# Mixture-of-experts part of an attention and FFN block: all tokens' inputs held at once, five row slots, loads reordered, the projection bias added among the expert tiles

## The chip, the cores and the metric

The kernel runs on one core of a Trainium2 chip. The metric is the device time in microseconds (us) of one execution of the whole program. Times of the kernel before: 2683.24, 2677.79 and 2677.63 us; the median is 2677.79 us.

## The reference

A batch of 4 x 512 tokens with 512 features goes through cross attention (16 heads, context of 1601 rows), is added to itself, and then goes through an FFN of eight experts with two experts per token. The second part, which the change is about:

```python
x = x + xattn(layernorm(x), ctx_512, ...)
z = layernorm(x)
# _L0_ffn_ref(z):
logits = z @ router_w + router_b                     # 8 experts
topk_vals, topk_idx = jax.lax.top_k(logits, 2)
full_w = sum(one_hot(topk_idx, 8) * softmax(topk_vals)[..., None], axis=-2)
h = einsum('td,edf->etf', z, expert_w) + expert_b[:, None, :]
combined = einsum('etf,te->tf', silu(h), full_w)
out = combined @ proj_w + proj_b
y = z + out
x = x + norm_w * y / sqrt(mean(y * y) + 1e-6)
```

## The kernel before

All matrix products are made of float32 values split in a high and a low part, with three products in TensorE (PE) in place of one (`split_product`, L1352). Five instruction streams, one for each engine and one for SP's DMA queue, run in the order in which the code writes them, and wait for each other by semaphores (`wait_ge`). Nothing else orders the work: a wait holds back everything behind it in its stream.

The function `attention` (L109) handles four batches and stores each batch's result x1 to a scratch tensor in device memory. At its end SP issues the early inputs of the second part: the x1 rows of the first 8 of 16 token tiles (`x8`), small tables, and the weights of the eight experts, 1 MB each (L323 to L325).

The function `experts` (L1139) has four stages. A token tile is 128 tokens by 512 features.

*Routing.* In groups of four tiles VectorE (DVE) takes the layer norm's statistics (`z_stats`, L1556), ScalarE (ACT) takes a square root and norms the tiles in place (`z_norm`), PE transposes each (`turn_z`), ACT and DVE split the transposed tile in high and low (`z_high`, `z_low`), and PE multiplies with the router's weights (`route`). Between these, ACT, DVE and POOL split the expert weights (`weights_high`, `weights_low`). The normed tiles z are stored to `z_dram`. POOL adds the projection bias to each normed tile (`plus`, L1295), and SP stores the sum to `plus_dram` (`store_plus`, L1238). The buffer `x8` holds 8 tiles; groups 2 and 3 are loaded into the halves of groups 0 and 1:

```python
for g in range(4):                                        # L1243, SP
    sp.wait_ge(s["z_ready"], 4 * g + 4)
    sp.dma_start(z_rows[...4 * g...], half(g))            # store z
    for n in range(4 * g, 4 * g + 4):
        store_plus(n)                                     # waits for POOL
    if g < 2:
        ... wait for that store and for PE's transposes
        sp.dma_start(half(g), x1_dram[:, 4*g+8:4*g+12, :])
```

*Sort.* DVE chooses two experts per token (`choose`, L1601) and computes with two small products on PE the place of each token in a list sorted by expert, padded to 39 tiles of 128 (L1610 to L1665). `token_of` says which token stands in each place, `expert_of` which expert a tile has, `place_of` where a token's two results are. SP then loads the experts' biases, broadcast to all partitions (`eb`, L1255).

*Expert tiles.* For each of 39 tiles POOL issues an indirect DMA that gathers rows of z (`gather`, L1314, four slots), PE transposes (`turn_rows`) and multiplies with the expert's weights (`hidden`), DVE adds the expert's bias (`bias`), ACT applies silu, SP stores to `h_dram` (L1268).

*Projection.* For each of 16 token tiles POOL gathers the two rows of results per token into one of three slots (`fetch`, L1327), ACT scales one (`scale_rows`), DVE combines both (`combine`, L1692), PE transposes and multiplies with the projection, DVE adds the stored sum of z and bias (`add_residual`, L1701), ACT squares and takes roots, DVE scales (`finish`, L1712), POOL adds x1 (`residual`, L1335), SP stores the output and reloads the buffers for tile n+3 (`load_residual`, L1258). POOL's order here is `fetch(n + 3)`, then `residual(n)`.

Of the kernel before, what the change touches and what calls it, by code (L numbers as in the profile page):

```python
# [21 lines left out]
P = 128  # L22
# [25 lines left out]
ROUND = 1.5 * 2.0 ** 23  # L48

# [31 lines left out]
def build(nc, x, kv, w_first, w_keys, w_fold, router_w, router_b, expert_w, expert_b, proj_w,  # L81
          proj_b, norm_w, rope_q, rope_k, iota, out):
    with ExitStack() as ctx:
# [15 lines left out]
        for e in (3, 0, 4, 1, 5, 2, 6, 7):  # L99
            expert_inputs.append((early["ew"][:, e * KD:(e + 1) * KD, :], expert_w[e], weights_in[e]))  # L100
# [3 lines left out]
        with ExitStack() as mem:  # L104
            experts(nc, mem, sem, x1_dram, x1_stored, early, experts_in, weights_in, proj_w, expert_b,
                    everyone(norm_w), out)
# [1032 lines left out]
def experts(nc, mem, sem, x1_dram, x1_stored, early, experts_in, weights_in, proj_w, expert_b, norm_w, out):  # L1139
# [15 lines left out]
    zin = [sb(f"zin{i}", [P, D]) for i in range(4)]  # L1155
    with ExitStack() as shared:
        token = over(shared, "token", [P, 2, NT, TAU], F32R)
    h = [sb(f"h{i}", [P, D]) for i in range(3)]
# [15 lines left out]
    with ExitStack() as shared:  # L1174
        here = [over(shared, f"here{i}", [P, 4, P], F32R) for i in (0, 1)]
        logits, level, rest = (over(shared, name, [P, NT, E]) for name in ("logits", "level", "rest"))
        hot = over(shared, "hot", [P, 2, E, NT])
        either, reach, offset = (over(shared, name, [P, E, NT]) for name in ("either", "reach", "offset"))
        placed = over(shared, "placed", [P, 2, E, NT])
        below = over(shared, "below", [P, TAU, E])  # L1180
        over_tile = over(shared, "over_tile", [P, E, NT])
# [6 lines left out]
    chain = sb("chain", [P, E, NT])  # L1188
# [20 lines left out]
        half_in2 half_in3 z_var z_std z_bias z_ready z_stored z_turned z_hi z_lo plus_ready  # L1209
        plus_stored0 plus_stored1 routed dve_step gap_ready ratio_ready weights_ready chosen counted  # L1210
        tiles_ready places_ready here_ready here_used tokens_ready eb_in
        zin_in0 zin_in1 zin_in2 zin_in3 t_turned t_hi t_lo hid_ready hid_added h_ready
        h_stored0 h_stored1 h_stored2 rows_in0 rows_in1 rows_in2 scaled comb_ready c_turned c_hi c_lo projected
        plus_in0 plus_in1 plus_in2 res_in0 res_in1 res_in2 y_ready squared ms_ready rms_ready
        fin_ready out_ready out_stored0 out_stored1 out_stored2""".split()
# [3 lines left out]

    SPLIT = (3, 0, 4, 1, 5, 2, 6, 7)  # L1220
# [567 lines left out]
```

## Time and profile before

The profile is one profiled execution: its own time is 2684.79 us and the span from the first to the last instruction 2683.1 us.

| engine | busy us | share of the span |
|---|---|---|
| PE, matmul | 2397.2 | 89% |
| DVE | 1998.5 | 74% |
| ACT | 1624.2 | 61% |
| POOL | 912.5 | 34% |

The busy share is a mean over stages with different limits, and the granted TensorE clock over the span is 0.937 of full speed. The profile's row of the clock in 40 slices reads 0.9 and above for attention, then 5, 6, 9, 8, 6, 8 tenths for the last six slices. A stage has to be read by itself: its window, its waits, its timeline.

### The profile page before, as it was taken

The page shows a single profiled execution, that of the slowest core. Times are in us where ns is not written, and L with a number is a line of the kernel's source. Part 1 is how long each engine was busy: PE and PEld are TensorE (multiplying, and loading weights), DVE is VectorE, ACT ScalarE, POOL GpSimd, SP SyncE. Part 2 cuts the span into 40 slices and gives each one's busy share as a digit, 9 for nine tenths or more (in the row PEclk, how much of TensorE's full clock was granted, in tenths as well). Part 3 has the DMA queues.
Part 4 walks back from the last instruction along what each step waited for, and adds up shares of the span by engine and source line. Part 5 has one row for each costly group of instructions (what it writes and reads, how often), then busy time and mean ns, then how long its engine had stood idle before and what let it go on. Part 6 is the DMA issues. An engine that isn't in the chain of part 4 may idle for free. (4 is left out here: it accounts for less than half of the span.)

```text
span 2683.1 us, 45555 instructions
## 1 busy us (share of the span) xinstructions
PE 2397.2 (89%) x14696; PEld 2147.0 (80%) x14696; DVE 1998.5 (74%) x3984; ACT 1624.2 (61%) x4177; POOL 912.5 (34%) x742
## 2 busy tenths in 40 slices
PE   5999999988999999879999999799999997459754
PEld 4899899966999999858999998679999996448643
DVE  5888888877888888768888888778888886354322
ACT  3666676646777767647767767467677765323321
POOL 1333333312344433114433333133333331433222
PEclk8999999998999999979999999899999999569868
DMA  3222222122222222122222221222222215335443
GB/s 124 65 65 65 65 65 65 47 82 64 65 56 55 55 57 58 60 65 55 55 57 60 55 61 45 79 55 56 60 56 58 55 48 217 108 116 189 128 130 121
DMA packets 113791, 204.08 MB, mean 76 GB/s; under 512 B 15572, under 2 KB 58968, under 8 KB 111512
## 3 DMA queue, kind: packets, MB, share of 16 engines
q1 hardware_dynamic: 107304, 178.34, 22.7%
q0 software_dynamic: 5680, 18.62, 2.4%
q10 hardware_dynamic: 576, 4.19, 0.4%
q8 instruction: 127, 2.08, 0.3%
q14 instruction: 104, 0.85, 0.1%
HBM read 123.96 MB, written 31.20 MB: 58 GB/s over the span
## 5 line engine op out<-in xcount | busy, mean ns | idle before, releaser
L673 ACT ACTIVATE eT_hi<-turn_bank 128x512 fp32r<-128x512 f32 (+1 forms) x1024 | 485.0, 513 | 307.0 <-PE turn_bank L483 303.6
L864 DVE TENSOR_TENSOR eT_lo<-turn_bank,eT_hi 128x512 fp32r<-128x512 f32 (+1 forms) x1024 | 570.2, 583 | 121.3 <-ACT eT_hi L673 118.6
L983 DVE TENSOR_REDUCE mx<-score_bank 128x1 f32<-128x402 f32 (+1 forms) x1024 | 554.0, 566 | 100.0 <-PE score_bank L468 99.4
L745 ACT ACTIVATE e<-score_bank,nmax 128x402 f32<-128x402 f32 (+1 forms) x1024 | 591.2, 594 | 11.6 <-DVE nmax L988 11.6
L483 PE MATMUL turn_bank<-ident,e 128*128 128x128 f32 (+1 forms) x3328 | 465.4, 273 | 14.6 <-DVE eT_lo L864 13.5
L467 PE MATMUL score_bank<-kr,qc_hi 128*128 128x402 f32 (+1 forms) x1024 | 402.4, 393 | 31.1 <-ACT e L745 11.1
L483 PEld LDWEIGHTS turn_bank<-ident,e 128*128 128x128 f32 (+1 forms) x3328 | 389.0, 140 | 46.4 <-issue 11.0
L335 POOL TENSOR_TENSOR wr_lo<-wr_in,wr_hi 128x768 fp32r<-128x768 f32 x64 | 118.2, 1847 | 841.5 <-ACT wr_hi L673 841.5
L468 PE MATMUL score_bank<-kr,qc_lo 128*128 128x402 f32 (+1 forms) x1024 | 356.2, 348 | 0.0
L355 POOL TENSOR_TENSOR straight<-straight,turned_q 128x512 f32<-128x512 f32 x180 | 230.3, 1293 | 216.4 <-DVE turned_q L874 216.4
L335 POOL TENSOR_TENSOR qr_lo<-straight,qr_hi 128x512 fp32r<-128x512 f32 x188 | 241.2, 1298 | 68.2 <-ACT qr_hi L673 66.7
L467 PEld LDWEIGHTS score_bank<-kr,qc_hi 128*128 128x128 f32 x1024 | 195.9, 191 | 70.2 <-ACT e L745 36.1
L504 PEld LDWEIGHTS ctx_bank<-eT_hi,kvl_hi 128*128 128x128 f32 (+1 forms) x1664 | 216.2, 191 | 17.2 <-DVE eT_lo L864 6.7
L504 PE MATMUL ctx_bank<-eT_hi,kvl_hi 128*128 128x256 f32 (+1 forms) x1664 | 221.8, 284 | 8.2 <-DVE eT_lo L864 8.2
L504 PE MATMUL ctx_bank<-eT_lo,kvl_hi 128*128 128x256 f32 (+1 forms) x1664 | 220.5, 283 | 0.0
L504 PEld LDWEIGHTS ctx_bank<-eT_lo,kvl_hi 128*128 128x128 f32 (+1 forms) x1664 | 216.2, 191 | 5.1
L504 PE MATMUL ctx_bank<-eT_hi,kvl_lo 128*128 128x256 f32 (+1 forms) x1664 | 217.6, 281 | 0.0
L504 PEld LDWEIGHTS ctx_bank<-eT_hi,kvl_lo 128*128 128x128 f32 (+1 forms) x1664 | 213.3, 189 | 0.0
L745 ACT ACTIVATION_READ_ACCUMULATOR e<-score_bank,nmax 128x1 f32 x1024 | 211.4, 206 | 0.0
L468 PEld LDWEIGHTS score_bank<-kr,qc_lo 128*128 128x128 f32 x1024 | 197.4, 193 | 8.2 <-issue 3.6
L930 DVE SCALAR_TENSOR_TENSOR x<-turn_bank,recip,x 128x512 f32<-128x512 f32 x256 | 180.4, 745 | 8.1 <-PE turn_bank L399 6.1
L673 ACT ACTIVATE qr_hi<-straight 128x512 fp32r<-128x512 f32 x192 | 121.1, 631 | 63.4 <-POOL straight L355 56.0
(207 smaller groups left out, 4246.3 us busy)
## 6 DMA issues: line engine op xcount, KB each, us to landing
wr_in<-in_w_first SPq DMA_DIRECT2D x64, 384.0 KB, 3.5
kr<-new_keys_hi SPq DMA_DIRECT2D x168, 100.5 KB, 2.2
kr<-new_keys_lo SPq DMA_DIRECT2D x168, 100.5 KB, 2.2
wq_in<-in_w_first SPq DMA_DIRECT2D x64, 256.0 KB, 2.7
wo_in<-wo_scratch SPq DMA_DIRECT2D x48, 256.0 KB, 2.7
h_scratch<-h SPq DMA_DIRECT2D x39, 256.0 KB, 2.0
early_ew<-in_expert_w SPq DMA_DIRECT2D x8, 1024.0 KB, 16.9
kr<-new_keys_hi SPq DMA_DIRECT2D x56, 99.0 KB, 2.2
```

The source lines that it names most:

```text
L335: return nc.gpsimd.tensor_tensor(out, full, f32(high), ALU.subtract)
L355: nc.gpsimd.tensor_tensor(straight[:, m, :], straight[:, m, :], turned_q[:, m, :], ALU.add).then_inc(rope_sum, 1)
L467: nc.tensor.matmul(score_bank[:, c, 0:width], q[0], k, start=True, stop=False)
L468: nc.tensor.matmul(score_bank[:, c, 0:width], q[1], k, start=False, stop=True).then_inc(scores_ready, 1)
L483: mm = nc.tensor.transpose(turn_bank[g % 2][0:rows, i, :], e32[:, lt * P:lt * P + rows], ident[:])
L504: mm = nc.tensor.matmul(out, kvl[kp][0:rows, lt, :], eT[half][ep][0:rows, lt, :], start=(part == 0 and lt == 0), stop=(part == 2 and lt == ...
L673: return nc.scalar.activation(out, in_, ACT.Copy)
L745: nc.scalar.activation(e32[:, lo:lo + width], score_bank[:, c, 0:width], ACT.Exp, bias=nmax[:, at.p, t:t + 1], accum_out=sums[:, at.p, t, ...
L864: return nc.vector.tensor_tensor(out, full, f32(high), ALU.subtract)
L930: nc.vector.scalar_tensor_tensor(x1[:, j, :], out, recip[:, p, j:j + 1], x1[:, j, :], ALU.mult, ALU.add).then_inc(op_done, 1)
L983: nc.vector.tensor_reduce(mx[:, c:c + 1], score_bank[:, c, 0:CHUNKS[c][2]], AX.X, ALU.max).then_inc(max_part, 1)
```

## The change

Groups 2 and 3 of the token tiles get a buffer of their own (`x8_late`) and are loaded at the start of `experts`, followed by the weights of the last four experts in the order of use, which `attention` no longer loads. The tables of the sort move into the memory of `x8`, so DVE waits for the first two stores of z ahead of the sort. The bias sums leave the routing stage: SP reads each normed tile back from `z_dram` during the expert tiles, POOL adds the bias between two gathers, SP stores the sum. The experts' biases are loaded after routing. Three operations for `expert_of` stand behind `token_of`. The gathered result rows have five slots. Every third residual is added by DVE. Both reloads of a residual slot share a semaphore. The diff, cut to its core:

```diff
-        for e in (3, 0, 4, 1, 5, 2, 6, 7):
+        for e in SPLIT[:4]:
             expert_inputs.append((early["ew"][:, e * KD:(e + 1) * KD, :], expert_w[e], weights_in[e]))
...
-        rows = [[over(shared, f"rows{k}_{i}", [P, D]) for k in (0, 1)] for i in range(3)]
+        rows = [[over(shared, f"rows{k}_{i}", [P, D]) for k in (0, 1)] for i in range(5)]
...
+        x8_late = over(shared, "x8_late", [P, 8, D])
...
-    half = lambda g: x8[:, g % 2 * 4:g % 2 * 4 + 4, :]
-    tile_at = lambda n: x8[:, n % 8, :]
+    four_of = lambda g: (x8 if g < 2 else x8_late)[:, g % 2 * 4:g % 2 * 4 + 4, :]
+    tile_at = lambda n: four_of(n // 4)[:, n % 4, :]
...
+    added = lambda n: ("dve_out", n // 3 + 1) if n % 3 == 2 else ("pool_out", n - n // 3 + 1)
...
             sp.wait_ge(x1_stored, 16 * B)
+            for g in (2, 3):
+                sp.dma_start(four_of(g), x1_dram[:, 4 * g:4 * g + 4, :]).then_inc(s[f"late_in{g}"], 16)
+            for e in SPLIT[4:]:
+                sp.dma_start(whole_weights(e), expert_w[e]).then_inc(weights_in[e], 16)
             sp.dma_start(pw_in[:], proj_w).then_inc(s["pw_in"], 16)
             sp.dma_start(nw[:], norm_w).then_inc(s["nw_in"], 16)
...
+            for g in range(4):
+                sp.wait_ge(s["z_ready"], 4 * g + 4)
+                sp.dma_start(z_rows[:, 4 * g:4 * g + 4, :], four_of(g)).then_inc(s[f"z_stored{g // 2}"], 16)
+            sp.wait_ge(s["z_stored1"], 16 * 2)
+            sp.wait_ge(s["z_turned"], NT)
+            for e in range(E):
+                sp.dma_start(eb[:, e, :], ...).then_inc(s["eb_in"], 16)
...
+            def load_residual(n):
+                if n >= 3:
+                    sp.wait_ge(s["y_ready"], n - 2)
+                sp.dma_start(z_plus[n % 3][:], plus_dram[:, n, :]).then_inc(s[f"res_in{n % 3}"], 16)
+                if n >= 3:
+                    sp.wait_ge(s[f"out_stored{n % 3}"], 16 * (n // 3))
+                sp.dma_start(x_res[n % 3][:], x1_dram[:, n, :]).then_inc(s[f"res_in{n % 3}"], 16)
+
+            def fetch_normed(n):
+                if n >= 2:
+                    sp.wait_ge(s[f"plus_stored{n % 2}"], 16 * (n // 2))
+                sp.dma_start(z_plus[n % 2][:], z_rows[:, n, :]).then_inc(s[f"z_back{n % 2}"], 16)
...
             for t in range(TILES):
                 sp.wait_ge(s["h_ready"], t + 1)
                 sp.dma_start(h_dram[t * P:(t + 1) * P, :], h[t % 3][:]).then_inc(s[f"h_stored{t % 3}"], 16)
-                if t == 4:
-                    for p in (0, 1):
-                        sp.wait_ge(s[f"plus_stored{p}"], 16 * (NT // 2))
+                if t % 2 == 0 and t // 2 < NT:
+                    if t >= 2:
+                        store_plus(t // 2 - 1)
+                    fetch_normed(t // 2)
+                if t == 2 * NT:
+                    store_plus(NT - 1)
+                if t == TILES - 4:
+                    for i in (0, 1):
+                        sp.wait_ge(s[f"plus_stored{i}"], 16 * (NT // 2))
                     for n in range(3):
                         load_residual(n)
...
             def plus(n):
-                pool.wait_ge(s["z_ready"], n + 1)
-                if n >= 2:
-                    pool.wait_ge(s[f"plus_stored{n % 2}"], 16 * (n // 2))
-                nc.gpsimd.tensor_tensor(z_plus[n % 2][:], tile_at(n), pb[:], ALU.add).then_inc(s["plus_ready"], 1)
+                pool.wait_ge(s[f"z_back{n % 2}"], 16 * (n // 2 + 1))
+                nc.gpsimd.tensor_tensor(z_plus[n % 2][:], z_plus[n % 2][:], pb[:], ALU.add).then_inc(s["plus_ready"], 1)
...
             for t in range(TILES):
                 gather(t)
+                if t % 2 == 0 and 6 <= t < 6 + 2 * NT:
+                    plus(t // 2 - 3)
 
             def fetch(n):
-                if n >= 3:
-                    pool.wait_ge(s["c_turned"], n - 2)
+                if n >= 5:
+                    pool.wait_ge(s["c_turned"], n - 4)
...
             for n in range(NT):
-                if n + 3 < NT:
-                    fetch(n + 3)
-                residual(n)
+                if n + 5 < NT:
+                    fetch(n + 5)
+                if n % 3 != 2:
+                    residual(n)
...
+            dve.wait_ge(s["z_stored0"], 16 * 2)
             dve.wait_ge(s["routed"], NT)
...
+            dve.wait_ge(s["here_used"], 2 * NT // 4)
+            nc.vector.tensor_copy(token_of[:], token_bank).then_inc(s["tokens_ready"], 1)
+            step(nc.vector.tensor_tensor(below[:], ...))
+            step(nc.vector.tensor_reduce(tile_sum[:], below[:], AX.X, ALU.add))
+            nc.vector.tensor_scalar(expert_of[:], tile_sum[:], -1.0, None, ALU.add).then_inc(s["tiles_ready"], 1)
             nc.vector.tensor_copy(place_of[:], pos[:]).then_inc(s["places_ready"], 1)
...
             def add_residual(n):
                 dve.wait_ge(s["projected"], n + 1)
-                dve.wait_ge(s[f"plus_in{n % 3}"], 16 * (n // 3 + 1))
+                dve.wait_ge(s[f"res_in{n % 3}"], 32 * (n // 3 + 1))
...
+                if n % 3 == 2:
+                    dve.wait_ge(s["fin_ready"], n + 1)
+                    dve.wait_ge(s[f"res_in{n % 3}"], 32 * (n // 3 + 1))
+                    nc.vector.tensor_tensor(x_res[n % 3][:], y[n % 2][:], x_res[n % 3][:], ALU.add).then_inc(s["dve_out"], 1)
```

## Rows read from the trace of the kernel before

**Rows 1.** Busy time by stage: stretch, length, engines (instructions), clock, DMA share, GB/s.

```profile
...
2269.50:2353.50 84.00, 41.32 (x192) 39.66 (x192) 31.02 (x70) 37.68 (x47) 37.70 (x22) 0.52 0.41 143
2383.40:2395.30 11.90, 2.04 (x8) 1.43 (x8) 0.69 (x1) 0.60 (x1) 4.88 (x5) 0.50 0.81 281
2395.30:2522.00 126.70, 126.70 (x617) 103.63 (x616) 54.59 (x77) 48.80 (x78) 34.13 (x34) 0.99 0.50 162
...
2545.10:2675.60 130.50, 68.01 (x212) 51.84 (x210) 40.95 (x85) 27.02 (x69) 42.06 (x39) 0.76 0.41 130
...
```

**Rows 2.** Timeline, routing: start, us, what, [idle before <-what ended it].

```profile
...
2273.14 0.33 SPq L1235 DMA_DIRECT2D pw_in<-in_proj_w  x1
...
2298.65 1.88 DVE L1562 BATCH_NORM_STATS2 z_stats<-early_x 128x6 f32<-128x512 f32 x3 [13.62 <-DMA early_x<-x_scratch]
...
2325.31 1.88 DVE L1562 BATCH_NORM_STATS2 z_stats<-early_x 128x6 f32<-128x512 f32 x3 [11.88 <-DMA early_x<-x_scratch]
...
```

**Rows 3.** By tile, residual buffers: count: ns min/median/max, first and last start.

```profile
...
L1338 POOL TENSOR_TENSOR x_res<-y,x_res x16: 1262/1278/1296, 2545.2 to 2675.7; 128x512 f32<-128x512 f32 x16
...
```

**Rows 4.** Busy time by stage, two rounds of the last stage.

```profile
...
2580.00:2600.00 20.00, 12.00 (x32) 9.10 (x32) 5.88 (x12) 4.04 (x10) 6.37 (x6) 0.66 0.41 130
...
```

**Rows 5.** Timeline, one round of the last stage.

```profile
...
2592.48 0.72 ACT L1514 ACTIVATE rows<-rows,r_w 128x512 f32<-128x512 f32 x1 [6.04 <-DMA rows<-h_scratch,r_place_of]
...
2593.24 0.75 DVE L1694 SCALAR_TENSOR_TENSOR rows<-rows,r_w 128x512 f32<-128x512 f32 x1 [6.61 <-ACT rows L1514]
...
```

**Rows 6.** Timeline, end of routing and begin of the sort.

```profile
...
2350.70 1.90 ACT L1450 ACTIVATE ew_hi<-early_ew 128x2048 fp32r<-128x2048 f32 x1
...
2354.45 1.40 DVE L1604 TENSOR_TENSOR level<-logits,r_top 128x128 f32<-128x128 f32 x1
...
2356.94 4.54 POOL L1304 TENSOR_TENSOR ew_lo<-early_ew,ew_hi 128x2048 fp32r<-128x2048 f32 x1
...
2357.48 4.22 DVE L1608 TENSOR_TENSOR hot<-level,r_best 128x128 f32<-128x128 f32 x1
...
2363.43 0.37 DVE L1608 TENSOR_TENSOR hot<-level,r_best 128x128 f32<-128x128 f32 x1
...
```

**Rows 7.** Timeline, the sort, expert of each tile.

```profile
...
2367.29 0.49 DVE L1629 TENSOR_TENSOR below<-r_first_tile,early_iota 128x320 f32<-128x320 f32 x1
...
2368.43 0.28 DVE L1633 TENSOR_TENSOR offset<-reach,count_bank 128x128 f32<-128x128 f32 x1
...
```

**Rows 8.** Chain that ended last: start, us, what; the second gather.

```profile
...
2385.64 8.66 DMA zin<-z_scratch,r_token_of
...
```

**Rows 9.** By tile, gathered expert inputs, issue to landing.

```profile
...
DMA to landing us min/median/max: 3.2/3.6/8.7
```

**Rows 10.** Timeline, one tile of the expert stage.

```profile
...
2470.74 0.60 PE L1359 MATMUL z_bank<-ident,zin 128*128 128x128 f32 x4
...
2473.82 0.63 ACT L1500 ACTIVATE h<-h 128x512 f32<-128x512 f32 x1 [1.85 <-DVE h L1676]
...
```

**Rows 11.** DMA issues 2416 to 2440: count, KB each, median us to landing.

```profile
...
h_scratch<-h SPq DMA_DIRECT2D x8, 256.0 KB, 3.7
z_plus<-plus_scratch SPq DMA_DIRECT2D x3, 256.0 KB, 5.4
x_res<-x_scratch SPq DMA_DIRECT2D x3, 256.0 KB, 5.7
zin<-z_scratch,r_token_of POOLq DMA_INDIRECT x9, 4.7
```

**Rows 12.** Timeline, the last tile.

```profile
...
2672.76 0.68 DVE L1706 TENSOR_TENSOR y<-hid_bank,z_plus 128x512 f32<-128x512 f32 x1
...
2675.68 1.26 POOL L1338 TENSOR_TENSOR x_res<-y,x_res 128x512 f32<-128x512 f32 x1 [1.50 <-DVE y L1715]
...
```

**Rows 13.** DMA issues 2540 to 2660.

```profile
...
out_dram<-x_res SPq DMA_DIRECT2D x12, 256.0 KB, 2.1
...
x_res<-x_scratch SPq DMA_DIRECT2D x12, 256.0 KB, 4.5
...
```

More of the change, by code:

```diff
@@ L48 @@
 ROUND = 1.5 * 2.0 ** 23
+SPLIT = (3, 0, 4, 1, 5, 2, 6, 7)
 class Place:
@@ L1137, in _, with experts @@
             batches(dve, batch)
-def experts(nc, mem, sem, x1_dram, x1_stored, early, experts_in, weights_in, proj_w, expert_b, norm_w, out):
+def experts(nc, mem, sem, x1_dram, x1_stored, early, experts_in, weights_in, expert_w, proj_w, expert_b, norm_w, out):
     sb = lambda name, shape, dt=F32: mem.enter_context(nc.sbuf_tensor(name, shape, dt))
@@ L1154, in experts @@
         over(shared, "kept_x8", EARLY["x8"])
-    zin = [sb(f"zin{i}", [P, D]) for i in range(4)]
     with ExitStack() as shared:
         token = over(shared, "token", [P, 2, NT, TAU], F32R)
+        here = [over(shared, f"here{i}", [P, 4, P], F32R) for i in (0, 1)]
+        logits, level, rest = (over(shared, name, [P, NT, E]) for name in ("logits", "level", "rest"))
+        hot = over(shared, "hot", [P, 2, E, NT])
+        either, reach, offset = (over(shared, name, [P, E, NT]) for name in ("either", "reach", "offset"))
+        placed = over(shared, "placed", [P, 2, E, NT])
+        below = over(shared, "below", [P, TAU, E])
+    zin = [sb(f"zin{i}", [P, D]) for i in range(4)]
     h = [sb(f"h{i}", [P, D]) for i in range(3)]
@@ L1174, in experts @@
     with ExitStack() as shared:
[L1175 to L1181, printed above, removed]
+        x8_late = over(shared, "x8_late", [P, 8, D])
     eb = sb("eb", [P, E, D])
@@ L1304, in weights_low @@
                 nc.gpsimd.tensor_tensor(lo, whole_weights(e), f32(hi), ALU.subtract).then_inc(s["w_lo_pool"], 1)
-            shared = [e for e in SPLIT if e not in OWN]
-            for g in range(4):
-                weights_low(shared[g])
-                for n in range(4 * g, 4 * g + 4):
-                    plus(n)
-            for e in shared[4:]:
-                weights_low(e)
+            for e in SPLIT:
+                if e not in OWN:
+                    weights_low(e)
             def gather(t):
@@ L1318, in gather @@
                                              ).then_inc(s[f"zin_in{t % 4}"], 16)
-            pool.wait_ge(s["z_stored"], 16 * 4)
-            pool.wait_ge(s["plus_ready"], NT)
+            for i in (0, 1):
+                pool.wait_ge(s[f"z_stored{i}"], 16 * 2)
             pool.wait_ge(s["z_turned"], NT)
@@ L1342, in _ @@
                 pool.wait_ge(s[f"h_stored{i}"], 16 * len(range(i, TILES, 3)))
-            for n in range(3):
+            for n in range(5):
                 fetch(n)
             for n in range(NT):
-                if n + 3 < NT:
-                    fetch(n + 3)
-                residual(n)
+                if n + 5 < NT:
+                    fetch(n + 5)
+                if n % 3 != 2:
+                    residual(n)
         @block.tensor
@@ L1430, in turn_comb @@
                     pe.wait_ge(s["c_lo"], n - 1)
-                turn(z_bank[n % 2], rows[n % 3][0], s["c_turned"])
+                turn(z_bank[n % 2], rows[n % 5][0], s["c_turned"])
             def project(n):
@@ L1512, in scale_rows @@
             def scale_rows(n):
-                act.wait_ge(s[f"rows_in{n % 3}"], 32 * (n // 3 + 1))
-                nc.scalar.activation(rows[n % 3][0][:], rows[n % 3][0][:], ACT.Copy, scale=w1[:, n:n + 1]).then_inc(s["scaled"], 1)
+                act.wait_ge(s[f"rows_in{n % 5}"], 32 * (n // 5 + 1))
+                nc.scalar.activation(rows[n % 5][0][:], rows[n % 5][0][:], ACT.Copy, scale=w1[:, n:n + 1]).then_inc(s["scaled"], 1)
             def comb_high(n):
```

57 lines of the change are left out of this document (21 added, 36 removed).

## The prediction

> **What bounds the kernel now.** I read the time by stage first, then the chain of waits, then each stage's rows. The 413.6 us from 2269.5 to the end are the mixture-of-experts part, which is all that the change touches. [Rows 1] split it: 84.0 us to norm and route 16 token tiles, 29.9 us to sort them, 11.9 us to start the gathers, 126.7 us for 39 expert tiles, 23.1 us until the first output is finished, and 130.5 us from the first residual add to the last. Only the 126.7 us have a full TensorE (126.70 busy at granted clock 0.99). In the other stages no engine is full, so waits set the time.
>
> Routing: VectorE stood idle 13.62 and 11.88 us ahead of its statistics, each time until a load of x1 rows landed [rows 2]. The load goes into the buffer that has just been normed, and SP issues it behind the stores of the first four bias sums, which POOL makes after a weight split. Last stage: the 16 residual adds span 130.5 us, 8.7 us each [rows 3]; in the steady part 10 us (a stretch of 20 us holds the 32 products of two rounds, [rows 4]). ScalarE's scaling of gathered rows waited 6.04 us for the gather and VectorE's combine follows it [rows 5]. In POOL's order the gather for slot n+3 stands behind residual n-1, so gather, scale, combine, finish and add follow each other once a round.
>
> **The change part by part.** Sums go against the profiled execution: span 2683.1, its own time 2684.79, which is 7.0 above the median 2677.79 of the timed runs. I subtract the gain from the median.
>
> *Tokens in place.* The second 8 tiles get their own buffer, loaded when attention's last store is in (SP's first issue today, 2273.14, [rows 2]). Ahead of them in SP's queue stands nothing; behind them 4 MB of expert weights, 1 MB of projection weight, a norm row, then the z stores. At the 281 GB/s that the chip moved in the gather-start stage [rows 1] 1 MB takes 3.7 us, so the third group of x1 is in by about 2279, the fourth by 2283. The statistics would ask for them at 2298.65 - 13.62 = 2285.0 and, after that shift, at 2325.31 - 11.88 - 13.62 = 2299.8. Both waits go: **-25.5 us**. Next late in each group would be ScalarE's square root, which waits for the statistics as before; that is inside the rows already. If the loads shared the queues with the weights instead of going first, 7 MB would land by 2300 and 13 of the 25.5 us would stay; these are the bounds (12 to 25.5). The moved weights cost nothing in the likely case: the last of them lands after 6 MB, 22 us, by 2296; ScalarE's last split starts at 2350.70 - 25.5 = 2325.2 [rows 6]. VectorE's new wait for the first two z stores has the whole sort queued behind it: 9 MB after 2273, 34 us, is 2307, and routing ends near 2328. Free, with 21 us to spare.
>
> *Bias sums leave POOL's first stage.* In the sort VectorE's operations on two SBUF operands take long while POOL adds: the comparison in L1608 took 4.22 us and ended 0.2 us after POOL's weight split, its undisturbed repeat 0.37; L1604 took 1.40 [rows 6]. Without the bias sums POOL's last split starts when ScalarE's ends, 2352.6, and takes 4.54, to 2357.15. It still covers L1604, which then ends near 2357.4; L1606 to L1608 follow at 0.3 to 0.4 each, to 2358.4. L1608 ended at 2361.7: **-3.2 us** (0 if POOL's splits slip behind each other, 5 if the last is over before the sort and both operations take what L1608's repeat takes, 4.22 + 1.40 - 2 x 0.37; I take the value between because the split's start is a row's).
>
> *Table operations moved.* Three operations that find each tile's expert go behind the token list; 2368.43 - 2367.29 = **-1.1 us** [rows 7]. They then run beside the first gather.
>
> *Bias rows of the experts.* Their eight loads, 2 MB, are issued after routing instead of beside the first gathers. The second gather took 8.66 us to land [rows 8]; the median over the 39 is 3.6 [rows 9]. PE's first tile waits for it: 8.66 - 3.6 = **-5.0 us** (0 to 5.5, since the least is 3.2).
>
> *Bias sums between the gathers.* POOL now stands at each of the 16 sums until z is read back, with the gathers queued behind; PE waits for those. Every second tile SP adds a store and a load. One tile takes 126.7/39 = 3.25 us. A tile's silu ends 3.7 us after its product (2474.45 against the next turn at 2470.74, [rows 10]). SP then issues the h store, the sum's store and the read-back, two issues of about 0.45 (0.33 is the one in [rows 2]) ahead of the third: 4.6. Landing 3.6, as for a gather of the same bytes from the same scratch, and the add 1.28: the gather behind it starts at 9.5 and lands at 13.1. It is needed five tiles, 16.2 us, after that product: 3.1 us to spare. In the stretch where six extra loads ran beside the gathers, loads took 5.4 and gathers 4.7 us [rows 11]: 4.6 + 5.4 + 1.28 + 4.7 = 16.0, spare 0.2, and PE was full there. So **0 us**; the bounds are 0 and +16 (1 us for each of the 16 sums, if landings go past the slow ones).
>
> *Last stage.* With five slots the gather for tile n+5 stands ahead of residual n, so three rounds pass between its issue and the need for it. The 6.04 us wait [rows 5] goes. Late next are three loops.
> VectorE and ScalarE: from the add of the last tile to its residual 2675.68 - 2672.76 = 2.92 us [rows 12]; with scale 0.72 and combine 0.75 in series 4.4 a round at most. The least is VectorE's own work, 40.95/13 = 3.2 [rows 1], and a third of a residual, 3.4. Near the middle, 3.9.
> The output buffers, three slots: residual, store, reload, add. The sum now waits for both reloads on one semaphore, where before the add waited for the bias sum alone and POOL for x1. Unloaded: store 2.1 + reload 4.5 [rows 13] + 2.92 + 0.72 + 0.75 + residual 1.28 + 0.1 = 12.4 us for three rounds, 4.1 each. With the landings of [rows 11] (3.7 and 5.7): 15.2, 5.1 each.
> DMA: 5 x 256 KB a round, 1.31 MB; share 0.41 at 130 GB/s [rows 1] means 317 GB/s when full, 4.1 us. At a round of 4.1 the engines would be full and landings not the short ones. So I take 4.9, near the loaded end. POOL's own work, 42.06/13 = 3.2 us, fits. 15 rounds x 4.9 = 73.5 against 130.5: **-57.0 us**; with 3.9 it is -72, with 6.0 (a rival below) -40.5.
>
> Sum: 25.5 + 3.2 + 1.1 + 5.0 + 57.0 = 91.8. 2684.8 - 91.8 = 2593.0 by the profiled execution, 2677.8 - 91.8 = **2586** by the median.
>
> **Rivals.** *TensorE stays at its low level in the last stage.* At round 10 the granted clock averaged 0.66 with 12.00 us busy in two rounds [rows 4], 6.0 us a round, near all at 1.2 GHz; at 2.4 GHz the same 16 products take the 3.25 of the expert tiles. Then a round is 6.0, the gain 34.8 + 40.5 = 75.3, the time 2602. For it: the engine pauses in every round today and was lowered. Against it: at 4.9 a round a low engine would never pause, and it rose to 0.99 when it was full. The Trainium skill ("TensorE: Matmul & The Clock Gate", HAM oscillation) tells of loops where a wait in each pass lowers the clock in each pass; by that the time would be this rival's. The trace agrees for today's rounds, with pauses of about 4 us in ten; no run here has shown a pause of 1 to 2 us.
>
> *Gathers come 1 us late at each bias sum*, and the clock dips now and then: +16 to +25, 2602 to 2611. For it: the spare is 0.2 us with slow landings. Against it: only one read-back at a time is under way, where [rows 11] had six.
>
> *The loads of x1 don't go first*: 13 us of the first gain stay, 2599.
>
> *Slower than before.* One mechanism: POOL waiting at the bias sums starves PE in every tile of the expert stage, so that TensorE stays at the low level there. A tile then takes the 6.0 us of [rows 4]: 39 x (6.0 - 3.25) = +107, against -91.8: 2693. It decides from a read-back plus gather that lands over 2 us past the slow case. Against it: at 6.0 a tile POOL has 5 us more for each pair, so the starving feeds itself out.
>
> **How the numbers follow.** Forecast 0.66, its own range 2568 to 2596 (rounds of 3.9 to 5.4, the upper port gain). Low clock 0.12, late gathers 0.13, loads not first 0.05, slower 0.03; 0.01 for no change. Low end of the range: 34.8 + 1.8 + 72 = 108.6, 2569, a little under it 2566. High end: round 6.0 and 16 us of late gathers, 34.8 + 40.5 - 16 = 59.3, 2618. A difference under 0.2% (5.4 us) can't be told from none. Faster 0.95, same 0.02, slower 0.03.
>
> **What would show it.** Right: routing in about 58 us with no idle ahead of the statistics; L1608 under 0.5 us and L1604 near 3; the first expert tile about 35 us earlier; expert tiles still at 3.25; residuals every 4 to 5.4 us, with scaling that no longer waits for gathers, and the add waiting for the reload. Wrong: idle PE ahead of its turns in the expert stage (the bias sums), PE busy 6.0 a round at 0.5 in the last stage, or rounds still near 10 (then the gather was not the wait).

## The result and the profile after

The kernel after takes 2594.81 us (median of four runs, 2591.41 to 2597.71) against 2679.10 (2677.63 to 2683.24): a ratio of 0.9683, 95% interval 0.9665 to 0.9700, or 84.3 us less. The forecast was 2586, range 2566 to 2618. The profiled execution took 2596.24 us, its span is 2594.3.

The part that the change touches went from 413.0 to 321.5 us by the two profiles, counted from the first statistics to the end of the span. The table cuts it where one operation starts: the first `logits` operation ends routing, the copy of `token_of` ends the sort, then come the first and the last silu, the first and the last residual add.

| stretch | before | after | gained | predicted |
|---|---|---|---|---|
| routing | 83.4 | 57.7 | 25.7 | 25.5 |
| sort | 29.6 | 25.1 | 4.5 | 4.3 |
| token list to first silu | 19.7 | 15.0 | 4.7 | 5.0 |
| first to last silu | 120.1 | 122.8 | -2.7 | 0 |
| last silu to first residual add | 22.3 | 25.3 | -3.0 | 0 |
| first to last residual add | 130.5 | 68.3 | 62.2 | 57.0 |
| to the end | 7.4 | 7.3 | 0.1 | 0 |
| sum | 413.0 | 321.5 | 91.5 | 91.8 |

The sum agrees to 0.3 us, and that is luck: two of its terms came out worse by 2.7 and 3.0 us and a third better by 5.2, and these misses cancel. First, the same stretches by busy time, with the columns of [rows 1] (the fourth line is the last stage, the fifth a steady piece of it):

```profile
2272.80:2330.50 57.70, 41.32 (x192) 39.66 (x192) 30.52 (x68) 37.16 (x46) 19.48 (x8) 0.52 0.59 228
2355.60:2360.30 4.70, 0.02 (x2) 0.04 (x1) 1.86 (x8) 0.00 (x0) 2.93 (x3) 0.50 0.27 76
2360.30:2493.40 133.10, 130.47 (x624) 105.12 (x624) 55.98 (x79) 49.56 (x79) 54.94 (x53) 0.98 0.67 219
2518.70:2587.00 68.30, 48.38 (x212) 36.32 (x210) 44.93 (x90) 27.12 (x69) 33.09 (x31) 0.94 0.74 235
2540.00:2560.00 20.00, 14.86 (x68) 10.82 (x66) 13.35 (x27) 8.09 (x21) 11.93 (x11) 0.98 0.79 250
```

The reader is to compare the fourth line with the last of [rows 1]: the same 212 products, but 48.38 us of TensorE in place of 68.01, at clock 0.94 in place of 0.76. With shorter waits the granted clock was higher. In routing TensorE's 41.32 us are the same to the digit; what went is idle time. The stretch 2269.5 to 2353.5 had two idle gaps of VectorE [rows 2]; here is its first operation on the third group in the timeline after, with no gap to report:

```profile
2275.80 0.80 SPq L1238 DMA_DIRECT2D x_late<-x_scratch  x2
2276.65 2.20 SPq L1240 DMA_DIRECT2D early_ew<-in_expert_w  x4
...
2287.62 1.87 DVE L1570 BATCH_NORM_STATS2 z_stats<-x_late 128x6 f32<-128x512 f32 x3
```

The end of routing and the begin of the sort, for [rows 6], again from the timeline:

```profile
2329.66 4.49 POOL L1313 TENSOR_TENSOR ew_lo<-early_ew,ew_hi 128x2048 fp32r<-128x2048 f32 x1 [1.95 <-ACT ew_hi L1458]
...
2330.86 0.29 DVE L1622 TENSOR_TENSOR logits<-logit_bank,logits 128x128 f32<-128x128 f32 x1
2331.19 0.29 DVE L1611 TENSOR_REDUCE r_top<-logits 128x16 f32<-128x128 f32 x1
2331.51 2.79 DVE L1612 TENSOR_TENSOR level<-logits,r_top 128x128 f32<-128x128 f32 x1
...
2334.98 0.37 DVE L1616 TENSOR_TENSOR hot<-level,r_best 128x128 f32<-128x128 f32 x1
...
2336.11 0.29 DVE L1612 TENSOR_TENSOR level<-rest,r_top 128x128 f32<-128x128 f32 x1
```

As forecast, `level` ends when POOL's split ends (2334.30 and 2334.15) and `hot` takes 0.37 where it took 4.22. The second gather's landing fell from 8.66 to 3.40 us, in the chain that ended last:

```profile
2356.76 3.40 DMA zin<-z_scratch,r_token_of
```

In the last stage the waits of SP's queue show what now sets the pace (line, what it waited for, total, times, longest):

```profile
SPq L1259 <- DMA out_dram<-x_res: 41.9, 13, 4.6
```

The chain that ended last reads the same way. Over 16 us it is made of landings of output stores and the short issues between them:

```profile
2539.79 4.19 DMA out_dram<-x_res
2543.97 0.02 issue
2543.99 0.33 SPq L1259
2544.32 0.04 issue
2544.37 5.46 DMA out_dram<-x_res
2549.83 0.02 issue
2549.84 0.33 SPq L1259
2550.18 0.04 issue
2550.22 5.41 DMA out_dram<-x_res
```

SP stores output n, waits for that very store to land (the reload of its buffer for tile n+3 is next in SP's code), issues the reload at L1259, and only then can store output n+1. The landings were 2.1 us in [rows 13]; here the median over the stage is 4.2 (the first line), and in the 20 us from 2540 to 2560, at a DMA share of 0.79, it is 5.4 (the second). 4.2 and the 0.4 of issues make 4.6, and the 15 rounds of the stage take 4.55 each:

```profile
out_dram<-x_res SPq DMA_DIRECT2D x15, 256.0 KB, 4.2
out_dram<-x_res SPq DMA_DIRECT2D x4, 256.0 KB, 5.4
```

VectorE waits too: its add needs both reloads of a slot on one semaphore, and that of x1 is the later:

```profile
DVE y L1714 <- DMA x_res<-x_scratch: 12.1, 7, 2.6
```

### The profile page after: what moved, and what is told of

It is laid out like the page before. It is cut to its first block and busy times, and to the rows that moved or that the text cites. A ratio compares the mean times of both kernels' runs of the same rounds, so it can differ in the third digit from the quotient of the medians.

```text
span 2594.3 us, 45555 instructions
## 1 busy us (share of the span) xinstructions
PE 2381.6 (92%) x14696; PEld 2133.8 (82%) x14696; DVE 1998.8 (77%) x3989; ACT 1626.0 (63%) x4177; POOL 905.4 (35%) x737
## 5 line engine op out<-in xcount | busy, mean ns | idle before, releaser
L337 POOL TENSOR_TENSOR qr_lo<-straight,qr_hi 128x512 fp32r<-128x512 f32 x188 | 241.2, 1298 | 67.4 <-ACT qr_hi L675 65.9
L506 PEld LDWEIGHTS ctx_bank<-eT_hi,kvl_hi 128*128 128x128 f32 (+1 forms) x1664 | 216.8, 191 | 17.2 <-DVE eT_lo L866 6.7
```

What stands on the lines that cost most here:

```text
L337: return nc.gpsimd.tensor_tensor(out, full, f32(high), ALU.subtract)
L506: mm = nc.tensor.matmul(out, kvl[kp][0:rows, lt, :], eT[half][ep][0:rows, lt, :], start=(part == 0 and lt == 0), stop=(part == 2 and lt == ...
```

## Experiments

Each run is cut into the stretches of the table. Remarks on their resolution: three kernels whose last stage is the changed kernel's (experiments 4 and 7 and three_sums in 5) had 68.3, 68.2 and 65.9 us there against 68.3, and a fourth that only loads another tensor in it (no_bias, also in 5) had 64.9. So under 3.5 us of that stage show nothing in one profile. The stretch from the first to the last silu is far steadier where POOL does not hold TensorE up: 120.1 to 120.2 in six profiles. Where it does, with the changed kernel's order of sums, it is 122.7 to 126.8 in eight.

**1. Five slots alone, in the kernel before.** Is the slots' share of the last stage the whole of it?

```diff
-        rows = [[over(shared, f"rows{k}_{i}", [P, D]) for k in (0, 1)] for i in range(3)]
+        rows = [[over(shared, f"rows{k}_{i}", [P, D]) for k in (0, 1)] for i in range(5)]
...
-                if n + 3 < NT:
-                    fetch(n + 3)
+                if n + 5 < NT:
+                    fetch(n + 5)
...
```

> The kernel before with five row slots and nothing else of the change (all adds on POOL, two semaphores, bias sums in the routing stage). Theory (slots alone make the gain of the last stage): the span of the residual adds falls from 130.5 to 66 to 75 us, where SP's wait for each output store sets it; the whole is 55 to 64 us faster than before, routing stays at 83.4 us. Rival (the gain needs POOL's relief): 90 us or more.

Measured: 2617.89 us, ratio 0.9751 (0.9723 to 0.9780). The adds by tile, and SP's wait in the kernel before (the first line of the second view) and here:

```profile
L1338 POOL TENSOR_TENSOR x_res<-y,x_res x16: 1260/1296/1307, 2544.2 to 2607.6; 128x512 f32<-128x512 f32 x16
```

```profile
SPq L1264 <- DMA out_dram<-x_res: 16.1, 13, 1.2
...
SPq L1264 <- DMA out_dram<-x_res: 39.9, 13, 4.5
```

The residual span is 63.4 us against 130.5 [rows 3], a little under the 66 to 75 that were expected: the slots alone give 67 us, no less than the whole change gives in this stage. The whole is 68 us faster, where 55 to 64 were expected. SP's wait for its own store grows from 16.1 to 39.9 us: it comes with the shorter round, and it is there with two semaphores too, which this kernel has.

**2. Three slots, in the changed kernel.** The reverse of the first.

```diff
...
-                if n + 5 < NT:
-                    fetch(n + 5)
+                if n + 3 < NT:
+                    fetch(n + 3)
...
```

> The changed kernel with the gathered rows back in three slots (the gather for n+3 ahead of residual n), all else as changed. Theory (the slots took the gather out of the round): the span of the residual adds, 68.3 us, goes back to 105 to 130 us; not quite to 130.5, since POOL no longer makes every third add and its next gather does not wait for that one. Rival (VectorE's third of the adds, or the loads at the end of the expert stage, brought the gain): 68 to 80.

Measured: 2634.55 us, ratio 0.9813 (0.9783 to 0.9843).

```profile
L1345 POOL TENSOR_TENSOR x_res<-y,x_res x11: 1259/1282/1297, 2519.5 to 2627.0; 128x512 f32<-128x512 f32 x11
L1727 DVE TENSOR_TENSOR x_res<-y,x_res x5: 691/692/693, 2539.3 to 2623.4; 128x512 f32<-128x512 f32 x5
```

The span is 107.5, not 130.5. Taking the slots away costs 39 us; adding them to the kernel before gave 67. The likely reason is what stands ahead of a gather on POOL. Its timeline here has, in three rounds, one add with one fetch behind it and one add with two, because the third add is VectorE's; a gather then waits for POOL's adds less often. This is argued from the timeline: no run takes VectorE's third out of the kernel with three slots. By it the two parts of the change have one benefit in common, and with five slots VectorE's third buys nothing that these runs can tell (experiment 6).

**3. The two waits of the last stage, one by one and together.** The changed kernel's add waits for both reloads on one semaphore, and SP's queue waits for the store. `split_sem` gives the reload of the sum a semaphore of its own:

```diff
-                sp.dma_start(z_plus[n % 3][:], plus_dram[:, n, :]).then_inc(s[f"res_in{n % 3}"], 16)
+                sp.dma_start(z_plus[n % 3][:], plus_dram[:, n, :]).then_inc(plus_in[n % 3], 16)
...
```

> The changed kernel with one edit in the last stage: the two reloads of a residual slot count on two semaphores again, so the add on VectorE waits for the bias sum alone and only the residual add waits for x1. In the changed kernel the span from the first to the last residual add is 68.2 us. Theory A (SP's queue sets the round: it waits for each output store to land before it issues anything else, 41.9 us in 13 waits): the span stays at 66 to 69 us, because SP's order is the same. Theory B (the shared semaphore sets the round: VectorE waited 12.1 us in 7 waits for x1): the span falls by about 12 us to 56. Theory C (the DMA engines are full at a share of 0.79): stays at 68.

`sp_order` issues the reload of x1 one output later, so that SP never waits for the store that it has just issued:

```diff
-                if n + 3 < NT:
-                    load_residual(n + 3)
+                if n + 3 < NT:
+                    load_sum(n + 3)
+                if n >= 1 and n + 2 < NT:
+                    load_x1(n + 2)
...
```

> The changed kernel with one edit in the last stage: after output n SP issues the bias sum's reload for n+3 and x1's reload for n+2, one round later than before, so that the store it has to wait for has landed; the semaphore stays shared. Theory A (SP's in-order wait): SP's waits of 41.9 us go. But x1 now arrives a round later and the add waits for it, so two rounds become residual, issue 0.4, reload 4.8, add to residual 4.4, residual 1.3, 11.3 us: 5.6 a round, span 66 to 76 us; the wait moves from SP to VectorE. Theory B (shared semaphore): 68 or more. Theory C (DMA full): 68.

`both` has both edits.

> Both edits, two semaphores and the later reload of x1. Theories A and B together (two waits in series, each covers the other): neither is left, the round is VectorE's loop of 3.6 to 4.4 us, span 54 to 62 us, about 10 us less than the changed kernel in all. Theory A alone: about the same as that. Theory B alone: as the first kernel of this set. Theory C (DMA full): 68, and the DMA share stays at 0.79 with nothing gained.

Measured in one set of runs: split_sem 2585.95 us, ratio 0.9641 (0.9625 to 0.9657); sp_order 2596.16, 0.9682 (0.9666 to 0.9698); both 2583.63, 0.9637 (0.9621 to 0.9653). By the profiles the residual span is 66.4, 73.5 and 57.4 us. split_sem's 1.9 us are within what two profiles differ by. The waits tell more. With the semaphores parted SP still waits for its stores, and VectorE's add now waits for the reload of the sum, which SP issues behind that wait:

```profile
SPq L1260 <- DMA out_dram<-x_res: 41.7, 13, 5.0
...
DVE y L1715 <- DMA z_plus<-plus_scratch: 8.2, 7, 2.2
```

With SP's order changed and the semaphore still joined, SP waits for the adds, and the add waits longer, for a reload that now comes one output later (12.1 us in 7 waits in the changed kernel):

```profile
DVE y L1722 <- DMA x_res<-x_scratch: 17.1, 10, 4.2
```

With both, neither is left:

```profile
SPq L1262 <- DMA out_dram<-x_res: 0.9, 2, 0.6
```

By the profiles the two limits lie side by side: remove either one alone and the other holds the round, remove both and 10.9 us go (7.5 against the shortest like stage). For the pair that is shown: best1 in experiment 8 has 58.2 us there, and by the timed runs it is 9.5 us below three_sums (experiment 5), which differs from it in these two edits alone (0.9612, upper end 0.9628, against 0.9652, lower end 0.9635). That SP's order alone gives nothing is shown as well, since sp_order's time is the changed kernel's. That parted semaphores alone give next to nothing rests on one profile. The timed runs do not bear it out: split_sem lies only 2.3 us above both, within the intervals, where the profiles have 11.2 us between them from the first statistics to the end, and its profiled execution was the slowest of its four, that of both the fastest. What parting alone is worth stays open.

**4. Late loads.** The second 8 tiles have their own buffer, but SP loads them where the kernel before did, after the store and the transposes of an earlier group; all eight expert weights are loaded at the end of `attention` again; the bias sums stay in the expert stage.

```diff
-        for e in SPLIT[:4]:
+        for e in SPLIT:
...
-            for g in (2, 3):
-                sp.dma_start(four_of(g), x1_dram[:, 4 * g:4 * g + 4, :]).then_inc(s[f"late_in{g}"], 16)
...
+                if g < 2:
+                    sp.wait_ge(s["z_stored0"], 16 * g + 16)
+                    sp.wait_ge(s["z_turned"], 4 * g + 4)
+                    sp.dma_start(four_of(g + 2), x1_dram[:, 4 * g + 8:4 * g + 12, :]).then_inc(s[f"late_in{g + 2}"], 16)
```

> The changed kernel with the loads of the third and fourth group of x1 rows held back until the first and second group are transposed and stored, as the single buffer made it before, and with all expert weights loaded in attention as before; the bias sums stay out of the routing stage. Theory (both the buffer and the sums in SP's queue held the loads): the loads go out when the fourth and eighth tile are transposed, some 6 and 4 us earlier than in the kernel before; VectorE waits 7 to 8 us for each, and routing takes 73 us, between 57.7 and 83.4. Rival 1 (the sums in SP's queue were the whole cause): 58 to 60. Rival 2 (the buffer was): 80 or more.

Measured: 2601.61 us, ratio 0.9691 (0.9661 to 0.9721). Routing takes 66.2 us; 73 were expected, so this one missed. From the timeline:

```profile
2282.18 0.33 SPq L1247 DMA_DIRECT2D x_late<-x_scratch  x1
...
2287.50 1.88 DVE L1570 BATCH_NORM_STATS2 z_stats<-x_late 128x6 f32<-128x512 f32 x3 [4.05 <-DMA x_late<-x_scratch]
...
2306.43 1.88 DVE L1570 BATCH_NORM_STATS2 z_stats<-x_late 128x6 f32<-128x512 f32 x3 [4.15 <-DMA x_late<-x_scratch]
```

VectorE's two gaps are 4.05 and 4.15 us, in place of the 13.62 and 11.88 of [rows 2]. So with the loads late, taking the bias sums out of SP's queue and off POOL is worth 17.2 us of routing (83.4 to 66.2), and the early loads are worth another 8.5 (to 57.7). That does not split the 25.7 us by cause, since both parts bear on the same two waits. What the early loads give with the sums left in the routing stage was not run; they stand ahead of the sums in SP's queue, so they could take the whole of it. The stretch from the first to the last silu was 126.8 us here, 4.0 longer than in the changed kernel; the runs do not show why.

**5. The bias sums in the expert stage.** `three_sums` reads back into three buffers in place of two and stores a sum one step later, so that POOL comes to a sum that is already there; `no_bias` leaves the projection bias out altogether.

```diff
-                if t % 2 == 0 and 6 <= t < 6 + 2 * NT:
-                    plus(t // 2 - 3)
+                for n in range(NT):
+                    if t == min(2 * n + 9, TILES - 1):
+                        plus(n)
```

> The changed kernel with one edit in the expert stage: three buffers for the bias sums in place of two, the sum for tile n three tiles later in POOL's order (behind gather 2n+9 instead of 2n+6), its store one pair later. In the changed kernel the 39 expert tiles take 129.5 us against 126.7 before, POOL waited 52.7 us for the read-backs and PE had four short waits for gathers. Theory (POOL's wait at the sums makes some gathers late): the stage falls back to 126.7 us, 2.5 to 3 us less in all, and POOL's wait for read-backs falls under 10 us. Rival (the extra traffic of sums slows the gathers themselves): the stage stays at 129 and the gathers still land in 4.4 us or more with PE waiting.

```diff
-                if t % 2 == 0 and 6 <= t < 6 + 2 * NT:
-                    plus(t // 2 - 3)
...
-                if t % 2 == 0 and t // 2 < NT:
-                    if t >= 2:
-                        store_plus(t // 2 - 1)
-                    fetch_normed(t // 2)
```

> The changed kernel without the 16 bias sums, their read-backs and their stores: the last stage loads the normed tiles themselves, so the projection's bias is left out of the output. Theory (the sums between the gathers cost the expert stage 2.5 to 3 us and no more): from the first transpose to the last silu 133.1 falls to 130 to 131 us, as with three buffers; the last stage stays at 68. Rival (the traffic of the sums slows the stage as a whole): 128 or less.

Measured: three_sums 2589.07 us, ratio 0.9652 (0.9635 to 0.9668); no_bias 2586.55, 0.9634 (0.9598 to 0.9671). First to last silu: 120.2 and 120.1 us, as in the kernel before, where the changed kernel has 122.8. (no_bias was also expected to leave the last stage at 68; it came to 64.9.) In the changed kernel POOL's waits in this stage are:

```profile
POOL z_plus L1308 <- DMA z_plus<-z_scratch: 52.7, 16, 5.8
...
POOL zin L1322 <- PE z_bank L1367: 4.4, 1, 4.4
```

In three_sums:

```profile
POOL zin L1324 <- PE z_bank L1370: 55.4, 33, 4.4
...
POOL z_plus L1310 <- DMA z_plus<-z_scratch: 1.9, 1, 1.9
```

The same POOL that waited 52.7 us for read-backs waits 55.4 for PE to free a slot, that is, it runs ahead. And the traffic is not less. A piece of the stage in the changed kernel, one of two among the four from 2380 to 2460 in which TensorE was not full, with the columns of [rows 1]:

```profile
2440.00:2460.00 20.00, 19.31 (x96) 15.43 (x95) 7.94 (x12) 7.33 (x12) 10.69 (x11) 1.00 0.75 250
```

and in three_sums:

```profile
2380.00:2400.00 20.00, 20.00 (x100) 16.32 (x99) 9.98 (x15) 7.23 (x13) 10.93 (x10) 1.00 0.77 246
```

TensorE is full at a share of 0.77 and was not at 0.75. What cost 2.7 us was POOL standing still at a read-back with gathers queued behind it, not the 8 MB of added reads and writes. Only two of the sixteen sums did it. Here is the first; the transposes of one tile follow those of the last by 3.22 us when nothing is late:

```profile
2385.27 0.96 POOL L1322 DMA_INDIRECT zin<-z_scratch,r_token_of  x1 [0.16 <-issue]
...
2387.10 0.60 PE L1367 MATMUL z_bank<-ident,zin 128*128 128x128 f32 x4
...
2390.88 0.66 PE L1367 MATMUL z_bank<-ident,zin 128*128 128x128 f32 x4 [0.39 <-DMA zin<-z_scratch,r_token_of]
...
2394.66 0.60 PE L1367 MATMUL z_bank<-ident,zin 128*128 128x128 f32 x4
```

The gather issued at 2385.27 took 5.6 us to land. The late turn and the one behind it lost 0.6 us each. The other case is the turn at 2443.94: there the read-back ahead of the gather, issued at 2431.88, took 6.0.

**6. All residual adds on POOL**, in the changed kernel:

```diff
-    added = lambda n: ("dve_out", n // 3 + 1) if n % 3 == 2 else ("pool_out", n - n // 3 + 1)
+    added = lambda n: ("pool_out", n + 1)
```

> The changed kernel with all 16 residual adds on POOL, as before the change; five row slots, joined semaphores and load order stay. Theory (VectorE's third of the adds buys nothing and costs a little: with five row slots POOL is not what the last stage waits for, and an add on VectorE stands ahead of the next combine): the span from the first to the last residual add falls from 68.3 us to 64 to 67, because the kernel before with five slots alone needs 63.4 us and the changed kernel with parted semaphores 66.4. Rival (VectorE's third takes work off the loop): the span is 70 us or more. Everything up to the last stage as in the changed kernel.

Measured: 2591.59 us, ratio 0.9657 (0.9638 to 0.9677), span 66.2 us. That is inside the expectation and the rival's 70 is excluded, but 2.1 us are within the spread of this stage: VectorE's third is shown neither to help nor to harm.

**7. The experts' biases loaded late**, beside the first gathers, almost as before:

```diff
+            sp.wait_ge(s["here_used"], 2 * NT // 4)
+            sp.wait_ge(s["places_ready"], 1)
             for e in range(E):
```

> The changed kernel, but SP loads the eight broadcast expert biases where the kernel before did: after the last lane sum and the places, beside the first gathers. Theory (these 2 MB at the start of the gathers made the second gather land after 8.66 us): from the end of the sort to the first transpose and on to the first expert tile's products the kernel loses 4 to 5 us (start 4.7 us to about 8, second gather's landing from 3.4 to over 7 us), all else unchanged. Rival (the first gathers were faster because the expert weights and other loads are gone by then, and the biases do no harm): start stays at 4.7 to 5.2 us and the whole within 1 us.

Measured: 2591.47 us, ratio 0.9657 (0.9637 to 0.9676), which is not slower than the changed kernel: this edit is too small for the timed runs. In the stretch itself the time from the token list to the first silu is 18.0 us against 15.0, and the chain names the second gather:

```profile
2351.84 6.49 DMA zin<-z_scratch,r_token_of
```

It landed 3.1 us later than in the changed kernel (3.40), and the stretch is 3.0 longer; the start to the first transpose grew from 4.7 to 6.3, and all three figures are under what was expected (a loss of 4 to 5, a start of 8, a landing over 7). So 3.0 of the 4.7 us come from the biases' place. The edit does not restore that place wholly. In the kernel before the eight loads were issued 2.5 us ahead of the second gather, here 1.0, because `places_ready` now comes after the token list (the first two lines are of the kernel before):

```profile
2383.12 3.67 SPq L1256 DMA_DIRECT2D eb<-in_expert_b  x8
2385.64 0.94 POOL L1317 DMA_INDIRECT zin<-z_scratch,r_token_of  x1 [0.30 <-issue]
...
2350.84 3.90 SPq L1253 DMA_DIRECT2D eb<-in_expert_b  x8
2351.84 0.94 POOL L1324 DMA_INDIRECT zin<-z_scratch,r_token_of  x1 [0.30 <-issue]
```

That may be the other 1.7 us (8.66 against 6.49 in the landing); no run shows it.

**8. The mends together.** `best1` has both edits of experiment 3 and three_sums; `best_pool` has POOL make all adds besides. The diffs are those shown.

> The changed kernel with both mends of the last stage (parted semaphores of the two reloads, and SP's order by which it never waits for the store it has just issued) and with three buffers for the bias sums in the expert stage, stored one step later. Theory (the two costs are in different stages and add): expert tiles 130.6 us, span of the residual adds 57 to 58 us, the part from the first statistics to the end about 306 to 307 us, 2 to 3 us below the kernel with the two mends alone (309.2 us) and 14 to 15 below the changed kernel (321.5 us). Rival (the expert stage's gain is given back at the stage's end, where the later sums meet the last stores of h): the part stays at 309 us or more.

> The kernel with all three mends, and all 16 residual adds on POOL instead of two thirds. Theory (once no store or reload waits, VectorE's sum of work in a round is the loop, so 0.7 us less in every third round shows): the span of the residual adds is 54 to 56 us against 57 to 58. Rival (POOL becomes the loop: two gathers to issue and one add of 1.43 us in each round, each waiting for the one ahead): the span is 60 to 63 us.

Measured: best1 2579.57 us, ratio 0.9612 (0.9596 to 0.9628); best_pool 2576.04, 0.9603 (0.9586 to 0.9620). First to last silu 120.1 and 120.2, residual spans 58.2 and 55.4, the whole part 308.8 and 306.7 us. best1 misses its 306 to 307 by 2, and is only 0.4 below the 309.2 of `both`: of the 3.2 us that the third buffer gained between the silus, 2.0 went in the stretch from the last silu to the first residual add (25.1 us, 23.1 in `both`) and 0.8 in the last stage. So nearly all of the gain was given back by the profiles, as the rival said. The adds of best_pool:

```profile
L1357 POOL TENSOR_TENSOR x_res<-y,x_res x16: 1259/1295/1312, 2510.6 to 2566.0; 128x512 f32<-128x512 f32 x16
```

That is 3.7 us a round; POOL as the loop (60 to 63 us) is excluded, and the 2.8 us between the two are within the spread. Both versions are faster than the changed kernel (0.9612 and 0.9603, with upper ends of 0.9628 and 0.9620, against 0.9683 with a lower end of 0.9665). The same holds against pool_adds and late_eb, timed in the same set: both 0.9657, with lower ends of 0.9638 and 0.9637.

## Why the prediction came out as it did

*Base.* The forecast took 91.8 us off 2677.8 and said 2586; the gain by the stages is 91.5, and the time is 2594.8. The median of before moved to 2679.1 when a fourth run was added, which is 1.3. The other 7.2 us (91.5 against 84.3 by the medians) lie outside the changed part. Of these, 4.3 are where the two profiles lie in their runs: that of the kernel before was 5.7 above its median, that of the changed kernel 1.4. The rest is mainly the start, 2.7. The first statistics of the part start anywhere from 2266.4 to 2272.9 us after the span's start in the fourteen profiles, though the code ahead of them is the same but for where four of the weights are loaded; in the profile of the changed kernel it was 2272.8, in that of before 2270.1. The granted clock in that part is not one level either: in the row of the kernel before (not "0.9 and above" throughout, as said there) four of the first 34 slices read 8 or 7 tenths.

```profile
PEclk8999999998999999979999999899999999569868
```

That the runs of the changed kernel were among those with a long first part is argued from this one profile and not shown; late_eb, a stretch slower by 3 us, was timed 3.3 us below it. The prediction had the spread before its eyes, 7.0 us between the profiled execution and the median, and subtracted from the median.

*Tokens in place.* Right in size (25.7 for 25.5). The sentence on the gap named the sums' stores in SP's queue and POOL's splits ahead of them; the working then put the whole gain on the buffer and none on the sums' leaving, which experiment 4 shows to be worth 17.2 us by itself. Whether the buffer by itself is worth the whole, as the working has it, no run shows.

*Port.* `level` ends 0.15 us after POOL's split, `hot` is short: 4.5 us with the moved table operations for 4.3. The Trainium skill ("SBUF — State Buffer", SBUF: two separate sides) says that a VectorE operation with two inputs in SBUF and a GpSimd operation reading there hold one port pair in turn, each for its whole instruction. The timeline after agrees: while POOL ran, the two-input `level` took 2.79 us, but the sum of `logits` with one input in PSUM and the reduction with one input took 0.29 each.

*Bias rows of the experts.* 4.7 for 5.0, and 3.0 of it shown by experiment 7.

*Bias sums between the gathers.* Given as 0, measured +2.7. From 2380 to 2460 read-backs landed in a median of 4.2 us and gathers in 4.7, where the slow case of the working had 5.4 and 4.7; by these medians 1.4 us were to spare. The step that failed was to carry one pair of landings through for all sixteen sums: a gather of 5.6 and a read-back of 6.0 made two of them late (experiment 5). The sixteen times 1 us of the bounds did not come either.

*The end of the expert stage.* +3.0 us that the prediction did not have. SP now issues the six reloads for the first three outputs at tile 35, and the last stores of h land in 3.9 us (2482 to 2495, the second line) where they took 2.0 (before, 2510 to 2524, the first); POOL waits for those before its first fetch.

```profile
h_scratch<-h SPq DMA_DIRECT2D x6, 256.0 KB, 2.0
...
h_scratch<-h SPq DMA_DIRECT2D x5, 256.0 KB, 3.9
```

No run moved these loads, so this cause is argued from the landings. In the kernel with five slots alone, whose reloads come at tile 4, the stretch is 22.4 us against before's 22.3, so the two added fetches are not the cause.

*Last stage.* 62.2 for 57.0, a round of 4.55 us for 4.9. The step that failed is the loop. The prediction took a loop of three slots (store, reload, add, each once in three rounds) with loaded landings and came to 5.1 a round; the trace has a loop of one slot in SP's queue, the store's landing and 0.4 us of issue, beside the joined semaphore. That landings would be longer was right (a median of 4.2 for the store, where 2.1 was read before and 3.7 assumed), though the reloads landed in 4.7 and 3.1 where 5.7 was assumed. As the store's landing entered both loops, the number came out near; with another loop at work that is luck in part. By the loop that was named, parting the semaphore should have helped alone; its profile does not show that, and the timed runs leave it open.

*Rivals.* TensorE did not stay at its low level: 48.38 us busy at 0.94, with waits in nearly every round. The Trainium skill ("TensorE: Matmul & The Clock Gate", HAM oscillation) describes a loop in which the wait for a transfer in each pass brings the low level back. This trace, with 68.3 - 48.4 = 19.9 us of pauses in 15 rounds, or 1.3 a round on average, does not show it; the kernel before, with pauses of about 4 in a round of ten and a clock of 0.66 [rows 4], does. Gathers late at each sum by 1 us would have cost 16 us and cost 2.7. The loads went first. The starved expert stage did not come about: its clock is 0.98.

## What to carry to other kernels

A queue that waits for its own store before it goes on is a loop of one landing, however many buffers the data has; order the next issues ahead of that wait, and look for a second limit beside it before you judge the edit, since removing one of two may show nothing. An instruction that waits for memory costs little by its transfer and much by what is queued behind it: put it where its data has long been there. When two parts of a change bear on one wait, undo each alone in both kernels, since their gains don't add.

## What the runs showed of the hardware

The landing of the same 256 KB store had a median of 2.1 us in the last stage of the kernel before, at a DMA share of 0.41, and of 4.2 in that of the changed kernel, at 0.74; in 20 us at a share of 0.79 it was 5.4. TensorE stayed full in the expert stage beside loads at 0.77 (three_sums). The last stage at 286 GB/s and a share of 0.84 (best_pool, 2510 to 2566) still ran faster than at 235 and 0.74, so a share of 0.74 was not what held the changed kernel.
